# An attention and soft mixture-of-experts layer on 8 cores: the opening steps dealt out anew among GpSimd, VectorE and ScalarE, and a new order of the steps

**Profiler page.** One profiled execution on the slowest core, in us unless ns is written; L12 is line 12 of the kernel. 1 busy time (PEld: TensorE's weight loads), 2 busy tenths in 40 slices (PEclk: granted clock), 3 DMA queues, 4 the chain that ended last, 5 costly groups with the idle time before them and its releaser, 6 DMA issues.

```text
span 167.2 us, 2856 instructions; the slowest of 8 cores (166.5 to 167.2 us)
## 1 busy us (share of the span) xinstructions
PE 161.2 (96%) x1024; PEld 119.5 (71%) x1024; DVE 142.8 (85%) x239; ACT 138.6 (83%) x154; POOL 15.7 (9%) x29
## 2 busy tenths in 40 slices
PE   6999799999999999999999999999999999999993
PEld 6978587755364576878887568667766858998992
DVE  1798999899995898999999799899999898994314
ACT  3249689999999999999998998998999899998000
POOL 4307900342200000000000000000000000000000
PEclk9999999999999999999999999999999999999999
DMA  5894740000008800000000520000002500000002
GB/s 149 224 304 159 165 70 0 0 0 4 2 0 255 237 14 0 2 0 0 0 0 4 169 82 4 0 2 0 0 0 39 216 0 4 0 0 4 2 0 63
DMA packets 5293, 9.09 MB, mean 54 GB/s; under 512 B 416, under 2 KB 3232, under 8 KB 4768
## 3 DMA queue, kind: packets, MB, share of 16 engines
q1 hardware_dynamic: 5280, 8.91, 18.6%
HBM read 8.65 MB, written 0.26 MB: 53 GB/s over the span
## 4 chain that ended last, share of the span: by engine, by line
PE 91%; DVE 5%; ACT 1%; issue 1%; POOL 0%; POOLq 0%
PE ring L272 17%; PE ring L274 15%; PE ring L273 15%; PE pvb L381 9%; PE ring L458 6%; PE ring L279 4%; PE ring L367 4%; PE pvb L458 2%; PE bank L413 2%; PE bank L400 2%; PE bank L304 2%; PE bank L402 2%; PE bank L401 2%; DVE work L693 1%; PE bank L391 1%; PE pvb L355 1%
## 5 line engine op out<-in xcount | busy, mean ns | idle before, releaser
L745 DVE SCALAR_TENSOR_TENSOR acc<-E,acc 128x1024 f32<-128x1024 f32 x48 | 58.1, 1222 | 2.4 <-ACT E L556 1.8
L556 ACT ACTIVATE E<-ring 128x1024 f32<-128x1024 f32 x56 | 56.2, 1035 | 4.0 <-PE ring L274 3.8
L272 PE MATMUL ring<-phi_h,xT_h 128*128 128x512 f32 x112 | 45.8, 409 | 0.0
L274 PE MATMUL ring<-phi_h,xT_l 128*128 128x512 f32 x112 | 43.8, 391 | 0.0
L273 PE MATMUL ring<-phi_l,xT_h 128*128 128x512 f32 x112 | 43.7, 390 | 0.0
L549 ACT ACTIVATE probs<-ring 128x1024 f32<-128x1024 f32 x32 | 31.6, 1060 | 0.7 <-PE ring L367 0.6
L272 PEld LDWEIGHTS ring<-phi_h,xT_h 128*128 128x128 f32 x112 | 21.0, 188 | 8.0 <-issue 1.9
L274 PEld LDWEIGHTS ring<-phi_h,xT_l 128*128 128x128 f32 x112 | 21.0, 188 | 4.6
L273 PEld LDWEIGHTS ring<-phi_l,xT_h 128*128 128x128 f32 x112 | 21.1, 188 | 3.7
L381 PE MATMUL pvb<-probs,V 128*32 128x512 f32 x128 | 16.6, 602 | 0.0
L458 PE MATMUL ring<-y,LT 128*128 128x129 f32 x96 | 13.2, 275 | 0.0
(11 more groups left out here) (124 smaller groups left out, 223.7 us busy)
## 6 DMA issues: line engine op xcount, KB each, us to landing
W_sb<-W SPq DMA_DIRECT2D x4, 1024.0 KB, 5.7
W_sb<-x_rest SPq DMA_DIRECT2D x7, 256.0 KB, 7.9
acc<-phi SPq DMA_DIRECT2D x4, 256.0 KB, 6.2
y<-b SPq DMA_DIRECT2D x4, 256.0 KB, 6.2
x<-x_own SPq DMA_DIRECT2D x1, 256.0 KB, 3.0
out<-x SPq DMA_DIRECT2D x4, 64.0 KB, 1.7
work<-wq_t SPq DMA_DIRECT2D x1, 192.0 KB, 4.8
wp<-wp_t SPq DMA_DIRECT2D x1, 64.0 KB, 7.7
```

What stands on the lines that cost most here:

```text
L272: nc.tensor.matmul(dst, st_h, mv_h, start=True, stop=False)
L274: return nc.tensor.matmul(dst, st_l, mv_h, start=False, stop=True)
L556: nc.scalar.activation(E[:, d % E_RING, :], src, ACT.Exp).then_inc(ring_read, 1)
L745: nc.vector.scalar_tensor_tensor(out=dst, in0=E[:, d % E_RING, :], scalar=MOST, in1=dst, op0=ALU.min, op1=ALU.add).then_inc(sum_out, 1)
```

**Old kernel.**

| what | before |
|---|---|
| time, median of 3 runs | 169.10 us (169.09 to 169.12) |
| the profiled execution: its time; its span on the slowest core | 168.96 us; 167.2 us |
| TensorE busy | 161.2 us, 96% of the span |
| VectorE / ScalarE / GpSimd busy | 142.8 / 138.6 / 15.7 us |
| chain that ended last, shares of the span | TensorE 91%, VectorE 5%, ScalarE 1%, issue 1% |
| 0 to 9 us: TensorE / VectorE / ScalarE / GpSimd busy | 7.23 / 4.00 / 2.77 / 3.17 us |
| 9 to 21 us, the same | 10.71 / 11.34 / 8.49 / 7.05 us |
| 150 to 158 us, TensorE / VectorE / ScalarE | 8.00 / 3.14 / 4.07 us |
| mean of one ratio step on ScalarE / its addition on VectorE, 128x1024 | 1.035 / 1.222 us |
| granted TensorE clock | 1.0 on all cores |

**Task.**

```python
x = L0_attn_x                            # (8, 512, 128), float32
xn = _layernorm(x, axis=-1)
x = x + attn(xn, w_qkv, w_proj) + ffn(xn, phi, W, b)

def attn(x, w_qkv, w_proj):              # 16 heads of 8
    q, k, v = x @ w_qkv.T                # split into heads
    q, k = _rms_norm(q), _rms_norm(k)
    y = softmax(q @ k.T * 8 ** -0.5) @ v
    Vn = v / norm(v)
    y = y - sum(y * Vn) * Vn
    return y @ w_proj.T

def ffn(x, phi, W, b):                   # 64 experts with 32 slots each
    logits = einsum('bmd,dnp->bmnp', x, phi)
    dispatch = softmax(logits, axis=0)              # over the 8 batch entries
    combine = softmax(logits as (b, m, n*p), axis=-1)
    slots = einsum('bmd,bmnp->bnpd', x, dispatch)
    y = einsum('bnpd,nde->bnpe', slots, W) + b
    return einsum('bnpd,bmnp->bmd', y, combine)
```

**Modification.** GpSimd keeps the identity matrices, the constants and the power that gives the inverse roots; the addition of the epsilon and the low parts of the second half of `phi` go to VectorE. ScalarE, and no longer VectorE, rounds the high part of `w_qkv`. The own tokens are transposed into two PSUM tensors, half in each, and their high and low parts are made by halves; L0 begins with the first half. Before the first transposes there are 15 filler matmul pairs for 14, and the 2 behind them are gone. All four lists have a new order. The diff, with the lists and the declarations cut:

```diff
--- before.py
+++ after.py
@@ -37,7 +37,7 @@
 LN_EPS = 1e-5
 NORM_EPS2 = 1e-24
 SCALE = DH ** -0.5
-WARM_UP, AFTER_FIRST = 14, 2
+WARM_UP = 15
 ALIGN = 32
 MOST = 1e37
 
@@ -70,31 +70,31 @@
 PE_TEXT = """
-    xT0 L0 qkv0 qkv1 qkv2 qkv3 L1 L2 L3 L4 L5 xT1 L6 L7 xT2 D0 stackT0 stackT1 D1 stackT2 D2 xT3 A0 A1 stackT3 D3 D4
-    A2 pv0 xT4 A3 D5 A4 A5 pv1 xT5 D6 A6 A7 pv2 D7 A8 pv3 A9 A10 xT6 D8 D9 pv4 A11 A12 xT7 D10 pv5 A13 A14 D11 D12 pv6
-    A15 A16 D13 D14 D15 pv7 D16 D17 D18 D19 D20 A17 D21 D22 D23 Y0 D24 D25 D26 slots0 D27 D28 D29 D30 D31 D32 A18 A19
...
+    xT0 L0 qkv0 qkv1 L1 qkv2 qkv3 L2 L3 xT1 L4 L5 xT2 L6 L7 D0 D1 D2 stackT0 stackT1 D3 stackT2 xT3 stackT3 A0 A1 D4
+    D5 xT4 A2 A3 pv0 D6 xT5 A4 A5 pv1 D7 A6 pv2 A7 A8 xT6 D8 D9 pv3 A9 A10 D10 xT7 pv4 A11 A12 D11 D12 D13 A13 A14 pv5
+    D14 pv6 A15 A16 D15 D16 D17 D18 pv7 D19 D20 D21 A17 D22 D23 Y0 D24 D25 D26 slots0 D27 D28 D29 D30 D31 A18 A19 y0
...
 """
 ACT_TEXT = """
-    phi0 xT0 phi1 qkv0 qkv1 qkv2 phi2 qkv3 L0 L1 phi3 L2 rmsS L3 values L4 xT1 L5 L6 L7 xT2 D0 stackT0 stackT1 D1
-    stackT2 D2 xT3 A0 A1 stackT3 D3 D4 A2 A3 xT4 D5 A4 A5 xT5 D6 A6 A7 D7 A8 A9 yT0 xT6 A10 D8 D9 A11 A12 D10 xT7 A13
...
+    phi0 wqh xT0 phi1 L0 qkv0 qkv1 phi2 L1 qkv2 qkv3 L2 phi3 L3 xT1 rmsS L4 L5 xT2 L6 values L7 D0 D1 D2 stackT0
+    stackT1 stackT2 xT3 D3 A0 stackT3 A1 D4 xT4 D5 A2 A3 D6 xT5 A4 A5 D7 A6 A7 xT6 A8 D8 D9 yT0 A9 A10 D10 xT7 A11 A12
...
 """
 DVE_TEXT = """
-    stats0 phi0 norm0 wq xT0 stats1 phi1 stats2 stats3 rmsA norm1 rmsB diff1 norm2 rmsC diff2 xT1 split0 xT2 split1
-    norm3 diff3 stats4 D0 xT3 stats5 norm4 diff4 stats6 norm5 D1 diff5 xT4 D2 D3 norm6 stats7 xT5 diff6 D4 D5 D6 norm7
-    xT6 diff7 D7 xT7 D8 D9 D10 own D11 D12 max1 D13 max2 D14 D15 D16 D17 D18 D19 D20 max3 D21 D22 Y0 low0 D23 low1
...
+    stats0 phi0 norm0 wq xT0 stats1 phi1 stats2 norm1 phi2 norm2 diff1 rmsA diff2 phi3 rmsB xT1 rmsC xT2 stats3 split0
+    norm3 split1 diff3 D0 stats4 xT3 stats5 norm4 diff4 D1 norm5 xT4 diff5 D2 stats6 D3 xT5 norm6 diff6 stats7 D4 D5
+    xT6 norm7 diff7 D6 D7 xT7 D8 D9 D10 D11 D12 D13 max1 D14 own D15 max2 D16 low0 D17 max3 D18 D19 D20 max4 Y0 D21
...
 """
 POOL_TEXT = """
-    stats0 phi2 stats1 phi3 stats2 stats3 stats4 stats5 stats6 stats7
+    stats0 stats1 stats2 stats3 stats4 stats5 stats6 stats7
 """
 
@@ -231,6 +231,10 @@
         def read_done(engine, step):
 
             engine.wait_ge(bank_read_act if step[0] in ON_SCALAR else bank_read, READS[step] + 1)
+
+        def own_T(half):
+
+            return ring[:, 2, 0, :] if half else bank[:]
 
         def bank_at(k):
             return pvb if k < EARLY and k % 2 else bank
@@ -293,41 +292,45 @@
             def tokens_T(step):
                 n = step[1]
                 dst = bank_slot(step)
-                if n == 0:
-                    pe.wait_ge(ident_out, 2)
-                else:
+                if n > 0:
                     pe.wait_ge(dx_out, n)
                 for t in range(TT):
                     if n == 0:
                         pe.wait_ge(norm_out, t + 1)
                     src = xn[:, t, :] if n == 0 else dx[:, n % 2, t, :]
+                    if n == 0:
+                        dst = own_T(t // (TT // 2))
                     last = nc.tensor.transpose(dst[:, t * P:(t + 1) * P], src, ident[:])
+                    if n == 0 and t == TT // 2 - 1:
+                        last.then_inc(half_T, 1)
                 last.then_inc(bank_filled, 1)
-                if n == 0:
-                    warm(AFTER_FIRST)
 
             def qkv_products(step):
                 t = step[1]
                 dst = bank_slot(step)
                 qkv_out, m = dst[:, 0:3 * C], slice(t * P, (t + 1) * P)
-                pe.wait_ge(xTh_out, 1)
+                pe.wait_ge(xTh_out, 2)
                 pe.wait_ge(wq_out, 1)
                 nc.tensor.matmul(qkv_out, xT_h[:, 0, m], wq_h[:], start=True, stop=False)
                 pe.wait_ge(wq_out, 2)
                 nc.tensor.matmul(qkv_out, xT_h[:, 0, m], wq_l[:], start=False, stop=False)
+                pe.wait_ge(first_low, 1)
                 read_done(pe, ("xT", 0))
                 nc.tensor.matmul(qkv_out, xT_l[:, 0, m], wq_h[:], start=False, stop=True).then_inc(bank_filled, 1)
 
             def own_logits(step):
                 u = step[1]
                 dst = ring_slot(step)
-                pe.wait_ge(xTh_out, 1)
                 pe.wait_ge(phih_out, 2 * u // SUB + 1)
                 pieces = [slice((2 * u + n) * P, (2 * u + n + 1) * P) for n in range(2)]
-                for n, s in enumerate(pieces):
-                    nc.tensor.matmul(dst[:, n, :], phi_h[:, s], xT_h[:, 0, :], start=True, stop=False)
-                    pe.wait_ge(phil_out[2 * u // SUB], 1)
-                    nc.tensor.matmul(dst[:, n, :], phi_l[:, s], xT_h[:, 0, :], start=False, stop=False)
+                parts = [slice(0, NT // 2), slice(NT // 2, NT)] if u == 0 else [slice(0, NT)]
+                for k, m in enumerate(parts):
+                    pe.wait_ge(xTh_out, 1 if k < len(parts) - 1 else 2)
+                    for n, s in enumerate(pieces):
+                        nc.tensor.matmul(dst[:, n, m], phi_h[:, s], xT_h[:, 0, m], start=k == 0, stop=False)
+                        pe.wait_ge(phil_out[2 * u // SUB], 1)
+                        nc.tensor.matmul(dst[:, n, m], phi_l[:, s], xT_h[:, 0, m], start=False, stop=False)
+                pe.wait_ge(first_low, 1)
                 read_done(pe, ("xT", 0))
                 for n, s in enumerate(pieces):
                     last = nc.tensor.matmul(dst[:, n, :], phi_h[:, s], xT_l[:, 0, :], start=False, stop=True)
@@ -461,7 +464,8 @@
 
 
             pe.wait_ge(ident_out, 2)
-            warm(WARM_UP)
+            for n in range(WARM_UP):
+                nc.tensor.matmul(ring[:, n % RING_SLOTS, 0, 0:P], ident[:], ident[:], start=True, stop=True)
             for step in PE_PLAN:
                 name, n = step
                 if name == "xT":
@@ -510,10 +514,20 @@
                 s = slice(c * CW, (c + 1) * CW)
                 copy(phi_h[:, s], phi_raw[:, s]).then_inc(phih_out, 1)
 
+            def wq_high():
+                act.wait_ge(wq_in, 16)
+                copy(wq_h[:], wq_raw).then_inc(wq_out, 1)
+
             def tokens_high(step):
                 k = BANKS[step]
-                act.wait_ge(bank_filled, k + 1)
-                copy(xT_h[:, step[1], :], bank_at(k)[:]).then_inc(xTh_out, 1)
+                if step[1] == 0:
+                    act.wait_ge(half_T, 1)
+                    copy(xT_h[:, 0, 0:NT // 2], own_T(0)[:, 0:NT // 2]).then_inc(xTh_out, 1)
+                    act.wait_ge(bank_filled, k + 1)
+                    copy(xT_h[:, 0, NT // 2:NT], own_T(1)[:, NT // 2:NT]).then_inc(xTh_out, 1)
+                else:
+                    act.wait_ge(bank_filled, k + 1)
+                    copy(xT_h[:, step[1], :], bank_at(k)[:]).then_inc(xTh_out, 1)
 
             def bank_full(step):
                 k = BANKS[step]
@@ -643,9 +659,8 @@
                 for t in range(TT):
                     dve.wait_ge(stats_out, n * TT + t + 1)
                     nc.vector.bn_aggr(mean_var[:, n, t, :], stats[:, n, t, :]).then_inc(aggr_out, 1)
-                if n == 0:
-                    dve.wait_ge(aggr_out, TT)
-                    nc.vector.tensor_scalar(rstd[:, 0, :], mean_var[:, 0, :, 1], LN_EPS, None, ALU.add).then_inc(own_eps, 1)
+                dve.wait_ge(aggr_out, (n + 1) * TT)
+                nc.vector.tensor_scalar(rstd[:, n, :], mean_var[:, n, :, 1], LN_EPS, None, ALU.add).then_inc(eps_out, 1)
 
             def normed_tokens():
                 dve.wait_ge(rstd_out, 1)
@@ -671,13 +686,17 @@
 
             def tokens_low(step):
                 n = step[1]
-                src = bank_full(step)
-                dve.wait_ge(xTh_out, n + 1)
-                nc.vector.tensor_tensor(xT_l[:, n, :], src, xT_h[:, n, :].bitcast(F32), ALU.subtract).then_inc(bank_read, 1)
+                src = bank_at(BANKS[step]) if n else own_T(1)
+                first = NT // 2 if n == 0 else 0
+                if n == 0:
+                    dve.wait_ge(xTh_out, 1)
+                    nc.vector.tensor_tensor(xT_l[:, 0, 0:first], own_T(0)[:, 0:first], xT_h[:, 0, 0:first].bitcast(F32),
+                                            ALU.subtract).then_inc(first_low, 1)
+                dve.wait_ge(xTh_out, n + 2)
+                nc.vector.tensor_tensor(xT_l[:, n, first:NT], src[:, first:NT], xT_h[:, n, first:NT].bitcast(F32),
+                                        ALU.subtract).then_inc(bank_read, 1)
 
             def split_wq():
-                dve.wait_ge(wq_in, 16)
-                nc.vector.tensor_copy(wq_h[:], wq_raw).then_inc(wq_out, 1)
                 dve.wait_ge(wq_out, 1)
                 nc.vector.tensor_tensor(wq_l[:], wq_raw, wq_h[:].bitcast(F32), ALU.subtract).then_inc(wq_out, 1)
@@ -901,18 +920,8 @@
         @block.gpsimd
         def _(gp):
```

(62 more changed lines are left out.)

**Outcome.** Change in run time: -0.59%.

| what | before | after |
|---|---|---|
| time, median | 169.09 us (169.04 to 169.12, 4 runs) | 168.13 us (167.81 to 168.38, 4 runs) |
| ratio, 95% interval | | 0.9941 (0.9926 to 0.9956) |
| span of the profiled execution, by core | 166.5 to 167.2 us | 165.5 to 166.4 us |

The kernel became faster by 0.96 us, or 0.6%. Later runs of the kernel before, beside the experiments, had medians of 169.2 and 169.3 us.

What follows compares the result with a forecast made beforehand. The prediction took TensorE to bound the kernel from about 21 us on, with ScalarE close behind. Gains of 1.2, 0.2 and about 0.1 us, nothing in the middle and at the end: 169.1 - 1.5 gives 167.6 us, range 166.8 to 169.2.

Steps and rivals of the forecast that it cites:

- An idle 1.2 us ends a VectorE chain, and the order of the steps removes it: Opening, transposes of the first difference: TensorE's 1.2 us wait goes, as both differences are made earlier by VectorE.
- GpSimd's low parts hold VectorE up; handing them over is nearly even: Opening: VectorE saves about 0.9 us at scaling, perhaps 0.8 at squares, and pays 2 x 0.66 us for low parts.
- Nothing in the middle: Stretch behind the opening: TensorE is busy 24.92 of 25 us and its matmul count stays, so no gain.
- its way to the other side: Stacks behind D2, one more ScalarE copy: full ring or TensorE waits, some 2 us, about 169.8 us; slower, chance 0.15.
- About 0.1 for the start by halves, 0.2 for the shorter wait: Opening: half copies start the first logits earlier, about 0.1 us; TensorE's idle 0.2 us at the first logits goes.

**Why the prediction was right or wrong.**

The prediction was 167.6 us (166.8 to 169.2), faster; measured were 168.13 us for 169.09, a gain of 0.96 us where 1.5 was forecast. The main cause of the measured outcome: in the opening TensorE no longer waits for VectorE, since the new order makes the first differences ahead of the squares or just behind them, so that the first difference step D0 starts 1.60 us earlier on the same core (22.93 us for 24.53). New waits between 30 and 45 us, 1.0 us in all, take most of that back; a start of the first logits that is 0.3 us earlier on the median core, from making the own tokens' high and low parts by halves, and 0.15 us behind the maxima are added.

- **"An idle 1.2 us ends a VectorE chain, and the order of the steps removes it": right, and undersized.** That wait was gone. The order alone brought the lead: with only the new orders put into the old kernel, the distance from the first logits to D0 was 14.14 us for 15.74. Of the forecast, 1.2 us lay in this stretch, and 1.65 was measured (14.09 us in the changed kernel). Some 0.2 of the rest is a gap that the list of waits doesn't show: of the q, k, v matmuls of the kernel before, which start 0.17 us apart, one started 0.38 us behind the one before it.
- **"GpSimd's low parts hold VectorE up; handing them over is nearly even": right for the time.** With GpSimd's low parts gone, the scaling took 0.23 us for 1.20 and the squares of q and k 1.22 for 2.04. The handover alone brought D0 0.76 us closer to the first logits, more than even, of which 0.22 was left at the maxima, and the time was at a ratio of 1.0008 (0.9987 to 1.0028) to the kernel before. The Trainium skill's "Trainium Architecture — The Big Picture", section "What this means for kernel authors", says that VectorE and GpSimd share a pair of ports to SBUF and that one holds it exclusively instead of both getting a part; by that the trace agrees: the scaling of the kernel before, started beside GpSimd's subtraction, ended within 0.1 us of it.
- **What the prediction missed in that step: the two parts need each other.** With the new orders alone the work from the first logits to the transposes of the maxima took 98.5 us, more than the 98.22 of before, in spite of the lead at D0; with orders and handover, the own tokens whole, it took 97.6. With the orders alone, GpSimd's addition of the epsilon took 0.55 us instead of 0.20 beside VectorE's split of the first stack (of q and k, which TensorE transposes) and its power 1.99, and VectorE idled 0.90 us for them, ahead of the second stack. In the changed kernel VectorE added the epsilon in 0.17 us, the same power took 1.38, and VectorE didn't wait. The two kernels also differ in who rounds `w_qkv` and in the fillers, so that the handover's part is read from this trace and not shown by a run that changes it alone. An estimate that adds up the parts one at a time (0 and less than 0) would have forecast no gain.
- **"Nothing in the middle": this step failed.** The term was 0 and measured a loss of 1.07 us on the same core: the lead of 1.60 us at D0 was 0.53 us at the maxima. TensorE waited 0.33 us at 31 us for a copy of a stack and 0.46 us at 32.5, at the fifth difference step, for the exponential of the fourth, both ScalarE's, and 0.23 us at 44.5 for a difference that VectorE made late: it had idled 0.30 us for a power of GpSimd's that took 1.92 us; from 25 to 50 us it was busy for 23.77 us, where it had been for 24.92. Before the change ScalarE had been busy for 24.68 of these 25 us, and the prediction quoted that number without drawing on it: whoever gives TensorE a lead there also has to give it to ScalarE. The prediction had the mechanism, a full ring and a wait for the first stacks, only as its way to the other side, at 2 us; it came true at half that size. Behind the maxima the step was off the other way: up to the combine steps the changed kernel took 36.26 us for 36.41, with no wait of TensorE's in either and the same matmuls in another order. It took 36.22 with the new orders alone and 36.4 with the handover alone, so the orders bring it; by what isn't shown.
- **It isn't VectorE that takes the lead back in this order.** With 1.3 us of VectorE's work left out ahead of the stacks, the time stayed at 168.15 us and the waits were the same to a tenth. It is the order that takes VectorE's stacks off the path: with the stacks' transposes spread among the differences as before, the kernel took 169.01 us, and leaving out the same work then gained about 0.8 us. That ScalarE takes the lead back is read from the trace, where it is busy without a gap from the exponential of the third difference step to that of the fourth; no run gave it less to do. That it is the burst of three copies isn't shown either: with them spread, and VectorE's work left out, TensorE waited 0.8 us for ScalarE at the fifth difference step, and the maxima came no earlier behind the first logits (97.6 us).
- **"About 0.1 for the start by halves, 0.2 for the shorter wait": right together, 0.3 us on the median core, but not on every one.** The first logits began at 8.32 us for 8.66 on the median core, and at 8.83 for 8.79 on core 1, the slowest in both profiled executions. The wait itself stayed (0.3 us for 0.2), so the 0.2 us forecast for it didn't come; the halves alone brought more than their 0.1. With the own tokens whole again the wait was 0.8 us, and the first logits began at 8.98, 0.3 later than before the change: the sum of the two terms came out by luck. The first transposes begin later in the changed kernel, at 7.38 us for 7.03 on the median core, and with one filler less they began at 7.33, so the 15th filler doesn't explain it.

Left open: whether ScalarE's list could be ordered so that the lead is kept. Spreading the copies didn't do it, but in that trial ScalarE's list and TensorE's disagreed on two steps. With the handover alone, the lead of 0.76 us at D0 went down to 0.22 by the maxima; waits for VectorE's results, of 0.28 us for a stack and of 0.17 for a difference, are most of it.

**What to carry to other kernels.**

When a change removes a wait of the bounding engine, look up what the next engine in line was doing in the stretch behind it: if it was busy for 99% there, as ScalarE was here, expect a good part of the lead to be given back where it frees a buffer. Two parts of a change that measure zero or less alone can make a gain together, where the one makes a lead and the other keeps it from being lost; so undo each part from the whole too, and don't only add each to the old kernel. To see such shifts, compare the start times of the same step on the same core, from the first common step on; in the changed kernel it was steady to about 0.1 us from L0 to the maxima, where the spans of the cores lay 0.9 apart.

**What the runs showed that was not expected.**

VectorE and GpSimd hold each other up both ways: GpSimd's 128x512 subtraction stretched VectorE's 128x128 scaling from 0.23 to 1.20 us, and VectorE's split of a 128x1024 stack stretched a power of 128x4 elements on GpSimd from 1.01 to 1.99 us. So even a tiny GpSimd step is late when it falls beside the wrong VectorE step. In the changed kernel the 8 powers still took a mean of 1.34 us for 1.08 before, and one of them, at 1.92 us, is behind TensorE's last wait of 0.23 us.

The fillers' rate isn't the same on all cores, at a granted clock that the profile gives as 1.00, 2.4 GHz, throughout. The changed kernel, TensorE's busy time and matmuls by microsecond, on core 0:

```profile
4.50:5.50 1.00, 1.00 (x7) 1.00 0.17 66
5.50:6.50 1.00, 1.00 (x12) 1.00 1.16 310
```

and on core 1:

```profile
4.50:5.50 1.00, 1.00 (x6) 1.00 0.93 180
5.50:6.50 1.00, 1.00 (x7) 1.00 1.24 332
6.50:7.50 1.00, 1.00 (x7) 1.00 0.86 178
```

Fillers that are counted as a number thus end at different times: the first transposes began at 6.90 us on core 0 and at 7.88 us on core 1, though the normalized tokens were begun at 6.50 and 6.55. What makes the rate change isn't shown by any of these runs.
